# Third and fourth sequences' running sums as 0/1 matmuls, four more batches of minima by integer arithmetic, constant biases as numbers

## What was changed

- **Minima by bits.** `BY_BITS` gains batches 8, 10, 12 and 14: DVE loses four operations of 128x4x64, POOL gains four `both` and four `split`.
- **Group 2's mixer by token.** For sequences 3 and 4 dt, values and what follows are computed with tokens on the partitions. The four scans are no longer done on DVE; four matmuls with tables of 0 and 1 (128x128, for tokens of the same chunk up to this one, ends of chunks up to this one, and past chunk ends) do them, and two turns bring the result back to channels. ACT copies each sum out of PSUM, POOL has the clips and products between them. The tables, with the rotation's cosines and sines by token and dt's bias, are a new input of 128x768 f32 (`tok`), loaded by one DMA after the rest of ctx.
- **Biases.** ACT's constants (`magic`, `minus_magic`, `eps_sb`) are given as numbers in the instruction. `rank_from` becomes the number 1 - 32, and the part that grows with the token is added by one more bf16 matmul per unit (`before` times `half`), 31 in all. The sign and its square are two steps of the order rather than one.
- **Layout in HBM.** x, ctx and the output are laid out with the token first, so that a partition's row of three sequences is one piece of 1,536 bytes, not three of 512. The reordering is done by the host.
- **Small ones.** Six memsets of POOL's front are gone, `keep`, `keepc` and others are smaller; `before` takes two more instructions of POOL; one semaphore fewer in the last round; `setup_wo` stands in the front rather than at 60 us.
- **The order.** The list is planned anew between the front and the tail.

The diff, cut to its core:

```diff
-BY_BITS = (1, 3, 5, 7, 9, 11, 13,)
+BY_BITS = (1, 3, 5, 7, 8, 9, 10, 11, 12, 13, 14)
+BY_TOKEN = 2
...
             sp.dma_start(ctx_sb[:, others, :], ctx_v[:, others, :]).then_inc(q["ctx_loaded"], 16)
+            sp.dma_start(tok[:, :], by_token[:, :]).then_inc(q["ffn_w_loaded"], 16)
...
             def vin(self, g):
+                ins = self.e.tensor_tensor(vin[:, c], vrot[:, c], dt_[:, c], ALU.mult)
+                if g == BY_TOKEN:
+                    self.e.wait_ge(*m[g].at("shrink_ready"))
+                    ins = self.e.tensor_tensor(lifted[:, c], vin[:, c], rise[:, c], ALU.mult)
...
+            def chunk_caps(self, g):
+                self.e.wait_ge(*m[g].at("fade_ready"))
+                self.st.done(self.e.tensor_scalar(grow[:, c], grow[:, c], HOP_MAX, 1.0, ALU.min, ALU.max))
+                self.st.done(self.e.tensor_scalar(shed[:, c], shed[:, c], 1.0, 1.0 / HOP_MAX, ALU.min, ALU.max))
+                self.st.wait()
+                self.e.wait_ge(*m[g].at("ecar_ready"))
+                self.capped[g] = self.st.done(
+                    self.e.tensor_tensor(shed[:, c], shed[:, c], ecar[:, c], ALU.mult))
+            def settle(self, g):
+                self.e.wait_ge(*m[g].at("scan_copied", 2))
+                self.st.done(self.e.tensor_tensor(settled[:, c], summed[:, c], ecar[:, c], ALU.mult))
+                self.st.wait()
+                self.e.tensor_tensor(seed_rows[:, c], settled[:, c], grow[:, c], ALU.mult)\
+                    .then_inc(m[g].sem("seeds_ready"), 1)
+            def carry_by_token(self, g):
+                self.e.wait_ge(*m[g].at("scan_copied", 3))
+                self.st.done(self.e.tensor_tensor(carried[:, c], carried[:, c], shed[:, c], ALU.mult))
+                self.st.wait()
+                self.e.tensor_tensor(final_rows[:, c], settled[:, c], carried[:, c], ALU.add)\
+                    .then_inc(m[g].sem("seeds_ready"), 1)
...
             def decays(g):
+                if g == BY_TOKEN:
+                    a.activation(rise[:, c], cc[:, c], ACT.Exp).then_inc(m[g].sem("shrink_ready"), 1)
+                    a.activation(ecar[:, c], cc[:, c], ACT.Exp, scale=-1.0).then_inc(m[g].sem("ecar_ready"), 1)
             def chunk_exps(g):
+                if g == BY_TOKEN:
+                    a.activation(grow[:, c], wide(TURN_BANK[g], which), ACT.Exp)
+                    a.activation(shed[:, c], wide(TURN_BANK[g], which), ACT.Exp, scale=-1.0)\
+                        .then_inc(m[g].sem("fade_ready"), 1)
+            def scan_copy(g, n, out_):
+                a.wait_ge(*m[g].at("scan_made", n))
+                return copy(out_[:, cols(which)], wide(TURN_BANK[g], which))
...
-                a.activation(barredT[:, u % MARKS, :], ps_rank[:, RANK_AT], ACT.Relu, bias=rank_from)\
+                a.activation(barredT[:, u % MARKS, :], ps_rank[:, RANK_AT], ACT.Relu, bias=1.0 - TOPK)\
...
+            def sum_rows(g, rows, over, made, n=1):
+                t.wait_ge(*m[g].at(made, n))
+                mm(wide(TURN_BANK[g], which), rows, over[:, cols(which)]).then_inc(m[g].sem("scan_made"), 1)
+            def turn_final(g):
+                t.wait_ge(*m[g].at("seeds_ready", 2))
+                for j, b in enumerate(MIXER_GROUPS[g]):
+                    ins = t.transpose(TURN_BANK[g][:, token(j)], final_rows[:, token(b)], ident)
...
                 mm(ps_rank[:, RANK_AT], by_sign[:, :], signT[:, n, :], stop=False)
+                mm(ps_rank[:, RANK_AT].rearrange("p (j s) -> p j s", j=HG), before[:, :],
+                   half[:, :].unsqueeze(1).broadcast_to([P, HG, S]), start=False, stop=False)
```

More of the change, by code:

```diff
@@ new lines @@
+    rank.0 conv_sigmoid.2 carry_cum.1 top.9 idle.4 carry.1 highs.4 gate_sigmoid.1 lows.4 lows.2 mix.1 barred.0 top.16
+    scores.6 mx_copy.1 bar_rest.0 turn_gaps.1 top.20 mixer_residual.1 scores_copy.6 exps.0 gated.1 scores.7 top.10
+    signs.1 silu.2 k_copy_low.1 project_out.1 idle.5 top.13 falls.1 project_dt.2 mixer_sum.1 v_attn_copy.1 nonzeros.1
+    mixer_mean.1 top.14 falls.2 rank.1 mixer_spread.1 ctx_turn.2 dt_exp.2 weigh.1 mixer_rstd.1 top.11 dt_cap.2
+    scores_copy.7 idle.6 top.15 barred.1 mixer_offset.1 idle.7 top.17 gaps.2 ctxT_copy.2 x1.1 lows.6 softplus.2
@@ L1478, in xqT_copy @@
                 a.wait_ge(*o[f].at("xqT_ready"))
[L1479 removed]
+                copy(xqT[:, cols(which)], wide(HEADS_BANK[f], which), bias=-MAGIC)\
                     .then_inc(o[f].sem("xqT_copied"), 1)
```

393 lines of the change are left out of this document (237 added, 156 removed).

## The computation

```python
# mixer: rmsnorm, causal conv (4 taps), silu, projection to dt, v, gate
dt = clip(softplus(dt_raw + dt_bias), 0.001, 2.0)
v_in = rope(v) * dt
# chunks of 32 tokens, all sums over tokens, per channel
L = clip(cumsum(-dt within the chunk), -20, 0);  L_st = L - max(L)
chunk_out = exp(L_st) * cumsum(exp(-L_st) * v_in within the chunk)
cum_decay = clip(cumsum(L at chunk ends), -80, 0)
ncd = clip(cum_decay - max(cum_decay), -20, 0)
carries = cumsum(shift(chunk_out at chunk ends * exp(-ncd))) * exp(ncd)
final = chunk_out + carries * exp(L)
x = layernorm(x + (head_mix(final) * sigmoid(gate)) @ out_proj_w)
# attention over ctx: 16 heads of 8 channels; of each row's 128 scores
# the 32 largest are kept, the others are minus infinity
x = layernorm(x + softmax(top32(Q K^T / sqrt(8))) V @ Wo + bo)
# feed-forward 128 -> 512 -> 128, activations, weights and biases rounded to 8 bits
x = layernorm(x + ffn(x))
```

## The kernel as it stood

| | before |
|---|---|
| times, three runs (us) | 129.57, 129.37, 129.21 (median 129.37) |
| span of the profiled execution, slowest core, 6 (us) | 128.1 |
| the other cores' spans (us) | 126.8 to 127.6 |
| busy: PE / PE weight loads (us) | 112.5 / 86.3 |
| busy: DVE / ACT / POOL (us) | 112.1 / 106.4 / 83.6 |
| chain that ended last: PE / POOL / ACT / issue / DVE / DMA | 35 / 17 / 17 / 11 / 11 / 6% |

### Its profile

The page is one execution under the profiler, slowest core; times in us unless marked ns, Lnnn a source line. Parts: engine busy times, 40 slices in busy tenths (PEclk is TensorE's granted clock), DMA queues, the critical chain, the costliest instruction groups (busy, mean ns, idle before and its releaser), DMA issues.

```text
span 128.1 us, 3290 instructions; the slowest of 8 cores (126.8 to 128.1 us)
## 1 busy us (share of the span) xinstructions
PE 112.5 (88%) x772; PEld 86.3 (67%) x772; DVE 112.1 (88%) x728; ACT 106.4 (83%) x350; POOL 83.6 (65%) x191
## 2 busy tenths in 40 slices
PE   6776899987998989898999999999989999999960
PEld 4454467854765678767868588777777977887640
DVE  5437579799999999979999999999999999998543
ACT  4365968999889999978997898999889999899532
POOL 6823655588998899987988767377647666651010
PEclk9999999999999999999999999999999999999998
DMA  3783000000000000000000000000000000100001
GB/s 65 171 261 123 2 10 3 0 0 0 0 0 3 5 0 0 3 0 3 0 5 3 0 3 5 0 3 0 3 0 5 0 0 3 44 5 0 0 0 41
DMA packets 3068, 2.45 MB, mean 19 GB/s; under 512 B 229, under 2 KB 2794, under 8 KB 3050
## 3 DMA queue, kind: packets, MB, share of 16 engines
q1 hardware_dynamic: 2906, 2.18, 6.2%
q10 hardware_dynamic: 144, 0.07, 0.2%
HBM read 1.99 MB, written 0.26 MB: 18 GB/s over the span
## 4 chain that ended last, share of the span: by engine, by line
PE 35%; POOL 17%; ACT 17%; issue 11%; DVE 11%; DMA 6%; SPq 2%; POOLq 0%; ACTq 0%; DVEq 0%
PE ps_scores L1559 7%; PE ps_ctx L1559 6%; DMA x_sb<-in_x 6%; PE ps_probsT L1559 5%; POOL gap L813 5%; PE ps_rank L1796 4%; PE ps_rank L1559 3%; PE ps_b L1559 3%; DVE top L913 3%; ACT barredT L1407 3%; DVE split L933 3%; ACT signT L1398 2%; POOL fall L823 2%; ACT sc_sb L1147 2%; PE ps_d L1559 2%
## 5 line engine op out<-in xcount | busy, mean ns | idle before, releaser
L913 DVE MAX8 top<-split 128x8 f32<-128x128 f32 (+1 forms) x180 | 37.2, 257 | 0.8 <-DVE split L933 0.8
L933 DVE MATCH_REPLACE8 split<-top,split 128x64 f32<-128x64 f32 (+1 forms) x120 | 28.2, 242 | 0.0
L813 POOL TENSOR_TENSOR gap<-sc_sb,top 128x256 f32<-128x256 f32 x31 | 19.7, 638 | 9.1 <-DVE top L913 7.5
L1559 PE MATMUL ps_scores<-kmaskT,qT 128*128 128x256 f32 x62 | 20.3, 409 | 1.6 <-ACT sc_sb L1147 0.8
L823 POOL TENSOR_TENSOR fall<-sc_sb,top 128x256 f32<-128x256 f32 x31 | 18.9, 616 | 3.3 <-PE ps_probsT L1559 2.9
L1559 PE MATMUL ps_probsT<-ident_sb,fall 128*128 128x128 f32 x124 | 19.8, 282 | 0.9 <-POOL fall L823 0.5
L1559 PEld LDWEIGHTS ps_probsT<-ident_sb,fall 128*128 128x128 f32 x124 | 16.7, 191 | 2.2 <-issue 1.0
L1559 PEld LDWEIGHTS ps_ctx<-vaug,prT 128*128 128x128 f32 x120 | 15.5, 191 | 0.7 <-ACT prT L1424 0.5
L1407 ACT ACTIVATE barredT<-ps_rank,cst 128x256 bf16<-128x256 f32 x31 | 14.6, 470 | 1.3 <-PE ps_rank L1559 1.1
L1559 PE MATMUL ps_ctx<-vaug,prT 128*128 128x9 f32 x120 | 15.5, 246 | 0.0
L1796 PE MATMUL ps_rank<-ident_sb,gap 128*128 128x128 f32 x62 | 12.6, 285 | 2.7 <-ACT barredT L1407 1.6
(11 more groups left out here) (343 smaller groups left out, 268.7 us busy)
## 6 DMA issues: line engine op xcount, KB each, us to landing
w_sb<-in_w SPq DMA_DIRECT2D x2, 256.0 KB
wts<-in_weights SPq DMA_DIRECT2D x2, 192.0 KB, 5.2
win_sb<-in_in_proj_w SPq DMA_DIRECT2D x1, 256.0 KB, 5.2
cst<-in_late SPq DMA_DIRECT2D x1, 204.5 KB, 5.3
x_sb<-in_x SPq DMA_DIRECT2D x1, 192.0 KB, 7.9
ctx_sb<-in_ctx SPq DMA_DIRECT2D x1, 192.0 KB, 8.0
out<-out_sb SPq DMA_DIRECT2D x1, 128.0 KB, 1.8
out<-out_sb SPq DMA_DIRECT2D x2, 64.0 KB, 1.6
```

Source lines behind the costliest of these rows:

```text
L813: g_.tensor_tensor(gap[:, u % MARKS, :, :], sc_sb[:, s, :, :], top[:, s, :, TOPK - 1:TOPK].broadcast_to([P, HG, S]), ALU.subtract)\
L913: ins = v.max(top[:, s, j, 8 * r:8 * r + 8], left(j))
L933: ins = v.match_replace(after(j), top[:, s, j, 8 * r:8 * r + 8], left(j), TAKEN)
L1559: return t.matmul(out_, lhsT, rhs, start=start, stop=stop)
```

## On the chip

Faster: a run takes 1.5% less time than it did.

The changed kernel took 127.94 us (median of 4 runs) where the kernel before took 129.47 beside it: a ratio of 0.985 with an interval of 0.981 to 0.988. In a second comparison, beside the experiments, it took 127.23 against 130.0, a ratio of 0.980 (0.976 to 0.984). The forecast was 126.8 us from 129.37, 2.6 us less.

A forecast was written before the change was run, and what follows sets the result against it. DVE's queue was taken to bound top-32 selection. Gains of -2.42 - 1.32 - 0.25 = -3.99 and losses of 0.3 + 0.5 + 0.4 + 0.2 = +1.4 gave -2.6: 129.37 to 126.8 us, 8-in-10 range 125.0 to 129.3.

The forecast's parts named there:

- The scans, -2.42: DVE, group 2's mixer: four scans leave, 1.88 us of slots plus a 0.54 us wait on POOL's seeds.
- The sign that I named, a window shorter by 3 us or more: Check for the scans: no 128x256 SCAN on DVE and its selection window shorter by 3 us or more.
- highs.2, +0.4: DVE at 24 us: longer wait on ACT's scores copy, beyond the present 0.75 us; +0.4, from 0 to 0.9.
- The chain by token, +0.5: Group 2's mixer through POOL, ACT and PE: +0.5 us of DVE wait at batch 8, from 0 to 2.4.
- The third rival, the late chain: Token chain late at batch 8: `nb` 6.1 us later, DVE stands there, slower at 131.5 us; chance 0.16.
- the fourth: Rival: `nb` comes when it did before, scan gain waited away, minima alone count; 128.9 us, chance 0.12.
- The minima, -1.32 + 0.3: DVE: four splits of 0.33 us leave, -1.32; waits on POOL's `split` give back 0.3, from 0 to 1.0.
- Number biases, -0.25: ACT at the program's end: about three instructions 0.083 us shorter each, -0.25, from 0 to -0.4; elsewhere only slack.
- PE, +0.2: One more bf16 matmul per unit, free in 13 units, a slot in 18: +0.2 us, from 0 to 2.0.
- The second rival: PE is the bound: 88.44 + 5.6 = 94.0 of 95.00 us busy, so time is 128.1 us; chance 0.08.
- The front, 0: Start of the span: x's load in longer pieces and a new 384 KB DMA; 0, from -0.7 to +0.5.
- Outside the span: Median time lies 1.27 us above the profiled span; taken as touched by no edit.

The follow-up runs named there:

- short_scans: Kernel before with the two long scans of the third and fourth sequences cut from 256 columns to 8; 128.78 us, ratio to before 0.991.
- seven_batches: Changed kernel with DVE making the minima of batches 8, 10, 12 and 14 again; 128.56 us, ratio to before 0.991.
- bits_only: Kernel before with only the four more batches of minima on POOL, three of them queued earlier there; 133.19 us, ratio to before 1.025.
- bias_in_memory: Changed kernel with three constants (barredT's and the two rounding constants) read from a memory column again; 129.12 us, ratio to before 0.992.
- A second set: Changed kernel with each unit's added bf16 matmul done twice at half the weight, same result; 127.77 us, ratio to before 0.987.
- layout_only: Kernel before with only the token-first layout of x, ctx and the output in HBM; 130.31 us, ratio to before 1.002.
- swap_rounds: Changed kernel with eight DVE rounds reordered, writes of maxima and minima kept at their number of rounds; 127.82 us, ratio to before 0.982.

## Review

### Why the prediction was right, and where its steps were not

The sign and the size of the sum were right, and the size by luck: the scans gave 1.0 us less than their term, the second sequence lost 0.7 more than its term, and the biases gave 1.35 more. The mechanism held in its main line only, that DVE's queue sets the time in most of the stretch.

- **DVE bounds the stretch.** It held in most of it. It does not hold in the last four units: there the added matmuls cost 0.8 us and slower biases 1.1 (batch 14 to the last norm: 16.36 and 16.60 against 15.53), with DVE's own work unchanged.
- **The scans, -2.42: the step that failed.** They stood between `high` of batch 3 and `high` of batch 8. That part takes 34.59 us before and 32.41 after, 2.18 less, but with 43 rounds where before had 44, and a round is 0.77: 1.41 us are left of the 2.42. In place of the rest stand three self-waits (batches 4, 6, 7) and one behind `high`, 3 x 0.19 + 0.12 = 0.7 us, and 0.22 us of waiting on POOL's `split`. The slots were real, but I priced each as if nothing ran under it. short_scans shows what did: under the first of them an ACT copy. The sign that I named, a window shorter by 3 us or more, did not come; the stretch is shorter by 1.9.
- **highs.2, +0.4: missed, beyond its range of 0 to 0.9.** The wait I named went down, 0.75 to 0.28, but 0.96 us of waits stand at that sequence's scans and 0.23 at the first `high`. From the first scores to `high` of batch 3 the loss is 1.06 us, of which 0.72 are such waits. The two terms together should have given 2.0 us by batch 8 and gave 0.35.
- **The chain by token, +0.5.** No wait at batch 8: `high` starts 0.20 us behind the strike-out ahead (66.74 and 66.94), as it does behind any. `nb` comes at 60.39 against 63.23, from the first scores 2.0 us earlier. The third rival, the late chain, fell, and so did the fourth.
- **The minima, -1.32 + 0.3.** seven_batches gives 1.02 at the last unit. Right, also in its cover: the only idle time on POOL's `split` is 0.22 us at batch 5. At the last norm it is 0.5, because of the end. The rule that elementwise work belongs on VectorE (the Trainium skill, GPSIMD Engine Reference, section 4.1 Engine selection) would have kept 0.7 us from the median core: by the measured slots POOL takes over four times as long, and still it was the cheaper place. The prediction calls this ratio worse than the page's factor of about two; but POOL makes the minima by two operations, and one of them, 0.73 us against the slot of 0.33, is 2.2 times as long, so by operation trace and page agree. bits_only is the case in which the rule would have been the better advice.
- **Number biases, -0.25: mis-sized.** bias_in_memory costs 1.6 us on the median core. I counted ACT's 2.7 us as slack since ACT has some 8 us free in the stretch, and did not ask where. In the last four units it has next to none, 0.27 us of 5.32 at the very end. The norms' numbers come on top and were not tried alone.
- **PE, +0.2.** A second set costs 0.8 us, all of it at the end. The first set's price was not measured by itself. The second rival fell: weight loads rose from 73.91 to 78.83 us of the stretch while it shrank. In the last 5.3 us of it PE is busy throughout, so there the rival holds in part.
- **The front, 0.** Right on the median core, and layout_only shows it apart.
- **Outside the span.** I took 1.27 us as fixed. Over 17 runs of before it is 1.77, over four of the changed kernel 1.9, in swap_rounds mostly 2.9 to 3.1, in seven_batches 2.3 to 3.0 in all six. The same spans can thus give times 1 us apart, and the 1.3 us between the times of seven_batches and the changed kernel are 0.7 on the median core; what lies outside was not studied.
- **The terms together.** At the last norm the parts are -1.41, +1.06, -0.54 for the minima and -1.40 for the biases, -2.3 in sum. About 0.3 of the biases' part falls before batch 8 and is counted twice, so -2.0 stand against the 1.94 measured. The parts come from different kernels and need not add up, and the first set of matmuls is not among them.

### What to carry to other kernels

A slot in a full queue is not what its removal gives: ask what finishes under it, another engine's copy or the engine's own previous result, and look for the next instruction that depends on its direct neighbour. Slack of an engine is local; an engine with 8 us free over 100 can be the last one in the final 6. Before a step is moved ahead in a queue, check what it waits for: a wait of 2.4 us in front of work that frees a buffer cost 3.2, and up to 5.9 where PE's clock fell as well.

### What the runs showed of the hardware

- VectorE takes 0.19 us longer to start a write that must wait for the end of its own instruction directly ahead (0.58 against 0.39 us behind two `MAX8`), and 0.12 us longer to read what the instruction ahead wrote (0.45 against 0.33 us). Neither is shown as idle time of any size in the profile; only start-to-start distances tell.
- A fall of PE's granted clock costs by itself. In the front a core with windows at 0.78 and 0.65 was 0.2 us behind a core at 1.00 at 8.2 us and 1.5 behind at 12.2. In the middle, behind the same wait of 2.4 us, cores with windows down to 0.62 lost 1.3 to 2.7 us more than the core that kept 1.00. At the end windows at 0.78 and 0.50 went with 0.8 us more from the last norm to the end.
- The same idling does not always bring it. Of two cores of one kernel in the same window, PE was busy 2.96 of 5 us on one and 2.62 on the other; the first was granted 0.62, the second 1.00.
- A scan of 8 columns lasted 0.61 us at one place and 0.15 at another of the same trace, so the short one did not save its columns' worth there; why is not shown (timeline of DVE, short_scans):

```profile
52.19 0.61 DVE L1019 TENSOR_TENSOR_SCAN fin<-shrink,vin 128x8 f32<-128x8 f32 x1
```
